# Gathered rows weighed and summed on VectorE instead of ScalarE and GpSimd, with gathers evenly spaced

### Which function is being tuned?

```python
q = (x @ Wq_pk)...                       # two sides, 8 heads, 32 wide
sim = einsum('pbnhd,pkhd->pbnhk', q, pk_keys)       # 64 subkeys a side
scores, idx = top_k(sim, 16)             # the best 16 of each side
score = scores[0][..., :, None] + scores[1][..., None, :]
final_scores, pk_idx = top_k(score, 16)  # the best 16 of 256 pairs
kv_scores = softmax(final_scores)
k = einsum('bnhk,bnhkd->bnhd', kv_scores, keys_table[ind])
v = einsum('bnhk,bnhkd->bnhd', kv_scores, values_table[ind])
# then causal softmax attention over 8 heads with these k and v, and Wo
```

### What was edited?

- The ring has three slots (`RING = 3`).
- Gathers are due every 3 beats over the whole period (192 beats / 64), from -48 to 141. `at_weigh(m)` is 6 beats after the last head's gathers end: 6, 54, 102, 150.
- GpSimd's `sums` and `add_up` are gone, and with them the semaphores `scaled` and `halved`; its program is only gathers.
- ScalarE's `weigh` is gone. Its wait for the softmax weights moves to `keep_dense` of the first dense head.
- VectorE gets a `weigh`: for a head it waits for the 16 gathers, multiplies rows 0 to 3 by their weights in place, then adds rows 4 to 7, 8 to 11 and 12 to 15, weighed, to these four running sums, and adds the four up in two steps, the last into kv. One group of four is due per beat, with a drain behind each group.
- TensorE's wait before `ranks` names the last user of a bank by a general expression. With 96 double steps and 3 banks it gives the same number.

```diff
-RING = 4
+RING = 3
...
-SUMS_AT = SELECT_END + 0.5
-GATHER_AT = SUMS_AT + 7 - BEATS
-GATHER_STEP = (BEATS - 28) / (2 * GATHERED * TOPK)
+GATHER_STEP = BEATS / (2 * GATHERED * TOPK)
+GATHER_AT = -TOPK * GATHER_STEP
+LANES = 4
...
-def at_weigh(m, part):
-
-    return at_gather(m + 1, 0) + 5 + 0.72 * TOPK * GATHER_STEP * part / 4
+def at_weigh(m):
+
+    return at_gather(m + 1, 0) + 6
...
             for q in range(2):
-                own = Pair(2 * it + q + 1, it + q, 1 - q)
-                interleave(sums(Pair(2 * it + q, it, q)), gather(own))
...
+                interleave(gather(Pair(2 * it + q + 1, it + q, 1 - q)))
...
+        def weigh(pair):
+            for m in range(2 * GATHERED):
+                p, h = divmod(m, GATHERED)
+                rows = gath[:, (2 * GATHERED * pair.par + m) % RING, :, :]
+                share = kv_w[pair.par][:, HEADS * p + h, :]
+                yield at_weigh(m)
+                dve.wait_ge(gathered[pair.par][m], 16 * TOPK * pair.half + 16 * TOPK)
+                for k in range(LANES):
+                    V.tensor_scalar(rows[:, k, :], rows[:, k, :], share[:, k:k + 1], None, ALU.mult)
+                V_sync()
+                for first in range(LANES, TOPK, LANES):
+                    yield at_weigh(m) + first / LANES
+                    for k in range(LANES):
+                        V.scalar_tensor_tensor(rows[:, k, :], rows[:, first + k, :], share[:, first + k:first + k + 1],
+                                               rows[:, k, :], ALU.mult, ALU.add)
+                    V_sync()
+                yield at_weigh(m) + TOPK / LANES
+                V.tensor_tensor(rows[:, 0:2, :], rows[:, 0:2, :], rows[:, 2:4, :], ALU.add)
+                V_sync()
+                V.tensor_tensor(kv[pair.par][:, p, :, h, :], rows[:, 0, :].rearrange("t (s c) -> t s c", s=2),
+                                rows[:, 1, :].rearrange("t (s c) -> t s c", s=2), ALU.add).then_inc(summed, 1)
...
         def keep_dense(pair, d):
+            if d == 0:
+                act.wait_ge(kv_w_ready, pair.n + 1)
...
-            if positive(TWOS * pair.n + u - PS_RING + 1):
-                hold(pe, weights_ready, TWOS * pair.n + u - PS_RING + 1)
+            last_user = u - PS_RING if u >= PS_RING else max(k for k in range(TWOS) if k % PS_RING == u) - TWOS
+            if positive(TWOS * pair.n + last_user + 1):
+                hold(pe, weights_ready, TWOS * pair.n + last_user + 1)
```

More of the change, by code:

```diff
@@ L141 @@
               "gap:5 gap_e:3 mix:6 hid:10.5 y:3.5 out")
-SUMS_AT = SELECT_END + 0.5
-GATHER_AT = SUMS_AT + 7 - BEATS
-GATHER_STEP = (BEATS - 28) / (2 * GATHERED * TOPK)
+GATHER_STEP = BEATS / (2 * GATHERED * TOPK)
+GATHER_AT = -TOPK * GATHER_STEP
+LANES = 4
 def mov_slot(d):
     return 2 if DENSE % 2 and d == DENSE - 1 else d % 2
-def at_weigh(m, part):
-    return at_gather(m + 1, 0) + 5 + 0.72 * TOPK * GATHER_STEP * part / 4
+def at_weigh(m):
+    return at_gather(m + 1, 0) + 6
 def at_gather(m, k):
     return GATHER_AT + GATHER_STEP * (TOPK * m + k)
-def at_add(m):
-    return SUMS_AT + 7.5 * m
 def after_dense(d):
@@ L454, in build @@
     gathered = [[sem(f"gathered{p}_{m}") for m in range(2 * GATHERED)] for p in range(2)]
-    scaled = sem("scaled")
-    halved = sem("halved")
     summed = sem("summed")
@@ L664, in gather @@
                     ).then_inc(gathered[pair.par][m], 16)
[L666 to L686, removed]
         interleave(gather(Pair(0, 0, 0)))
@@ L690, in _ @@
             for q in range(2):
-                own = Pair(2 * it + q + 1, it + q, 1 - q)
-                interleave(sums(Pair(2 * it + q, it, q)), gather(own))
-        last = Pair(PAIRS - 1, (PAIRS - 1) // 2, 1)
-        interleave(sums(Pair(PAIRS - 2, (PAIRS - 2) // 2, 0)), gather(last))
-        interleave(sums(last))
+                interleave(gather(Pair(2 * it + q + 1, it + q, 1 - q)))
+        interleave(gather(Pair(PAIRS - 1, (PAIRS - 1) // 2, 1)))
     @block.vector
@@ L1099, in _ @@
         V_sync()
-        over_pairs(dve, front, select, prep, nothing, back, nothing, nothing, nothing)
+        over_pairs(dve, front, select, prep, nothing, back, weigh, nothing, nothing)
     @block.scalar
@@ L1219, in tail, with nothing @@
             keep_dense(pair, DENSE - 1)
[L1221 to L1234, removed]
+        def nothing(pair):
+            return iter(())
         def sums(pair):
@@ L1314, in back @@
             A.preload_act_table_set("natural_log_exp_and_others")
-        over_pairs(act, front, select, prep, tail, back, weigh, sums, dense)
+        over_pairs(act, front, select, prep, tail, back, nothing, sums, dense)
     @block.tensor
```

### Where does the old version spend its time?

How to read it: one execution, slowest core, us unless ns; L and a number is a source line. 1 busy time by engine, 2 the same in 40 slices (tenths; PEclk the granted TensorE clock), 3 DMA queues, 4 the chain that set the end, 5 groups by cost and what they waited for, 6 DMA issues and landing times.

```text
span 12563.4 us, 306871 instructions
## 1 busy us (share of the span) xinstructions
PE 11693.5 (93%) x83744; PEld 9217.1 (73%) x83744; DVE 7596.5 (60%) x34881; ACT 9887.8 (79%) x24019; POOL 5630.3 (45%) x5162
## 2 busy tenths in 40 slices
PE   6999999999999999999999999999999999999998
PEld 4777777777777777777777777777777777777776
DVE  5665666566666666666666666666666666666662
ACT  5877778778787787787877878778778778787786
POOL 3444444444444444444444444444444444444443
PEclk9999999999999999999999999999999999999998
DMA  2333333333333333333333333333333333333332
GB/s 71 93 88 87 92 88 92 87 89 93 86 89 91 88 92 86 90 92 87 89 90 89 91 87 89 91 88 89 90 89 91 88 87 93 88 91 89 89 92 62
DMA packets 612079, 1109.95 MB, mean 88 GB/s; under 512 B 134096, under 2 KB 150992, under 8 KB 610384
## 3 DMA queue, kind: packets, MB, share of 16 engines
q1 hardware_dynamic: 479056, 820.60, 22.7%
q0 software_dynamic: 131072, 268.70, 7.9%
q10 hardware_dynamic: 288, 0.27, 0.0%
HBM read 1084.90 MB, written 4.19 MB: 87 GB/s over the span
## 4 chain that ended last, share of the span: by engine, by line
PE 73%; ACT 20%; issue 5%; DVE 1%; ACTq 1%; POOL 0%; DVEq 0%; POOLq 0%
PE p_d L1455 32%; PE p_s L1433 9%; PE p_s L1442 8%; PE p_g L1398 6%; ACT ew L1184 6%; ACT p_s L1179 5%; ACT gath L1232 3%; PE p_f L1382 2%; PE p_x L1604 2%; PE p_x L1540 2%; ACT prob L1262 2%; PE p_x L1597 2%; PE p_x L1526 1%; PE p_g L1462 1%; PE p_x L1578 1%
## 5 line engine op out<-in xcount | busy, mean ns | idle before, releaser
L1455 PE MATMUL p_d<-ew,tab 128*128 128x256 f32 x24576 | 6841.3, 388 | 53.2 <-ACT dense_t_sb L1190 48.9
L661 POOL DMA_INDIRECT gath<-in_table,idx x4096 | 4240.5, 1035 | 5567.4 <-PE p_d L1455 4431.8
L1179 ACT ACTIVATE p_s<-p_s 128x512 f32<-128x512 f32 x6144 | 3683.0, 599 | 2019.2 <-PE p_s L1433 2005.0
L1455 PEld LDWEIGHTS p_d<-ew,tab 128*128 128x128 f32 x24576 | 4049.6, 191 | 600.2 <-issue 239.4
L1184 ACT ACTIVATE ew<-p_s 128x512 f32<-128x512 f32 x6144 | 3709.1, 604 | 69.7 <-PE p_s L1442 69.7
L1442 PE MATMUL p_s<-mov,piece_sel 128*128 128x256 f16 x12288 | 2360.7, 274 | 209.4 <-ACT p_s L1179 169.7
L1433 PE MATMUL p_s<-mov,rank_sel 128*128 128x256 f16 x12288 | 2364.3, 274 | 38.9 <-issue 38.9
L1433 PEld LDWEIGHTS p_s<-mov,rank_sel 128*128 128x128 f16 x12288 | 1188.2, 99 | 833.4 <-issue 97.3
L675 POOL TENSOR_TENSOR gath<-gath 128x1024 f32<-128x1024 f32 (+2 forms) x768 | 1212.1, 1578 | 1227.4 <-PE p_d L1455 1132.2
L1442 PEld LDWEIGHTS p_s<-mov,piece_sel 128*128 128x128 f16 x12288 | 1140.0, 98 | 565.4 <-issue 425.9
L1232 ACT ACTIVATE gath<-gath,kv_w 128x128 f32<-128x128 f32 x4096 | 1451.9, 418 | 0.0
(11 more groups left out here) (237 smaller groups left out, 12745.8 us busy)
## 6 DMA issues: line engine op xcount, KB each, us to landing
tab<-in_dense_t SPq DMA_DIRECT2D x3072, 256.0 KB
gath<-in_table,idx POOLq DMA_INDIRECT x4096
xin<-in_x SPq DMA_DIRECT2D x64, 128.0 KB, 2.2
out<-h_out SPq DMA_DIRECT2D x64, 64.0 KB, 1.7
row_consts<-in_rows SPq DMA_DIRECT2D x1, 548.0 KB, 4.0
w_sb<-in_w SPq DMA_DIRECT2D x1, 512.0 KB, 5.5
w_sb<-in_w ACTq DMA_DIRECT2D x1, 256.0 KB, 4.2
gath<-in_wqpk_t SPq DMA_DIRECT2D x1, 256.0 KB, 5.3
```

What stands on the lines that cost most here:

```text
L661: G.indirect_dma_start(out=gath[:, slot, k, :], out_offset=None, in_=table[:, :], in_offset=bass.IndirectOffsetOnAxis(ap=idx[pair.par][:, ...
L1179: A.activation(bank[:, :], bank[:, :], ACT.Relu, scale=-STEEP).then_inc(penalty_ready, 1)
L1455: M(p_d[:, 0:2 * T], tab[:, u % TAB_RING, i, :], ew[:, c % EW_RING, :], start=(k == 0), stop=(k == CHUNKS - 1)).then_inc(product_done, 1)
```

### What were the times without the change?

| | |
|---|---|
| Median of 3 runs | 12,568.1 us (12,566.61 to 12,571.1) |
| Profiled execution | 12,565.68 us, its span 12,563.4 us |
| Mean granted TensorE clock | 0.984 of full |
| Busy PE, DVE, ACT, POOL | 11,693.5, 7,596.5, 9,887.8, 5,630.3 us |

### What did the forecast say?

TensorE, busy 93% of the span, with stretches of waiting for ScalarE's queue, was taken as the bound. 1.63 + 0.20 + 0.24 + 0.2 = 2.27 us a pair, 63 times, is 143 us: 12,425 us, range 12,300 to 12,600.

### What happened to the run time?

New time over old: 0.9834, so faster.

The changed kernel takes 12,358.7 us (12,358.2 to 12,360.3, 4 runs) against 12,567.4 us for the kernel before beside it: a ratio of 0.9834, with an interval of 0.9817 to 0.9851. That is 209 us less, where 143 were forecast. It lies in the range, but 16 us under the likeliest case's own range, in what rival A called "more comes back".

What follows compares the result with a forecast made beforehand.

Steps and rivals of the forecast that it cites:

- likeliest case: The whole change: 2.27 us a pair comes back, 12,425 us, with its own range of 12,375 to 12,485; chance 0.50.
- rival A: More comes back, at most the weighing's 339 us on the chain, also through less slow-clock time: below 12,375 us; chance 0.15.
- the sign: Faster by more than 25 us 0.75, within 25 us of no change 0.12, slower by more 0.13.
- ScalarE's relief: ScalarE loses the weighing: 2.98 us a pair comes back, not the 5.26 us that stand on the chain.
- The block at beat 150: VectorE's last block of a pair: 5.7 us against 5.02 us free, so TensorE waits 0.7 us for xh (L1360).
- the fourth stretch: Ahead of the expert layer, 8.63 us: gives back 0.2 us instead of 0.91, ending at 8.4 us.
- Rival D: VectorE's multiply-adds don't overlap, 0.35 us each: a block of 6.9 us, TensorE waits 1.9 us, 12,499 us; chance 0.10.
- four stretches: Places in a pair where ScalarE's weighing stands on the chain, 5.26 us in all; only 2.98 us can come back.
- first stretch: At the first softmax of the attention, 10.25 us: gives back the weighing's 1.63 us, falling to 8.6 us.
- second and third: At the attention's output copy and the second layer's key product: 0.20 and 0.24 us come back.
- room: A stretch's length less TensorE's own work in it, the most it can shrink: 2.53, 0.20, 0.24 and 0.91 us.
- Rival C: Slower: VectorE's block at beat 150, 8.0 us or more, delays xh and TensorE's transpose (L1360); up to 12,650 us; chance 0.13.

Runs made afterwards that it cites:

- e1: Kernel before without ScalarE's weighing (L1232), nothing in its place, rows added up unweighted: 12,307.1 us, ratio 0.9789.
- e2: Kernel before without GpSimd's three halving adds, only the last add of two rows left: 12,572.7 us, ratio 1.000.
- e4: Changed kernel with four ring slots and the old distance of gathers put back: 12,359.5 us.
- e3: Changed kernel with only VectorE's last block moved from beat 150 to 169.5, behind the steps that lead to xh: 12,305.1 us, ratio 0.9788.
- e6: Changed kernel with twelve more multiply-adds, on dead rows, in the first block of each pair (beat 6): 12,360.0 us.
- e9: Kernel before without the 22 of 32 pairs of ScalarE weighings that run outside the four stretches: 12,487.0 us, ratio 0.9930.
- e5: Changed kernel with twelve more multiply-adds, on dead rows, in the last block of each pair (beat 150): 12,676.7 us.

### Why was the prediction right, and where it was not?

**What limits, and the sign:** right. Only ScalarE's relief pays (e1), GpSimd's adds, the spacing, and the ring are worth nothing (e2, e4), TensorE's new wait expression neither (e3 has it and e1 has not, and they end 2 us apart), and of VectorE's four blocks only the one at beat 150 costs (e3, e6).

**The block at beat 150:** right, in size too. Forecast 5.7 us long and 0.7 us of wait; without the top-k steps woven between them, its instructions span some 5.5 us (0.95 + 1.28 + 2.49 + 0.51 + 0.29, start to start), and the fourth stretch lost 0.81 us to it (0.27 in e1, -0.54 here). The stretch itself came out at 9.07 us and not at 8.4, because less relief came with it (below). L1340's wait grew by 37.8 us in all, against 45. The multiply-add is recorded at 0.346 us, within the 0.28 to 0.36 forecast, and within a group the starts are 0.26 us apart in the median; forecast were 0.255. Rival D, no overlap, would have had them 0.35 apart; the rule of the Trainium skill that would make the same of it (VectorE: DVE Perf Modes, The DRAIN you can't avoid) does not hold here for four of them on separate rows; its own section adds that an operation which nothing holds starts earlier.

**The step that failed**, though the time lies in the range, is this: "In one pair in the middle ... I find all of it in four stretches." It looked for the weighing in the chain, and the chain shows it only where TensorE's matmul is seen to wait for ScalarE. Elsewhere TensorE's queue stops at the weight load in front of that matmul, and the profile has no releaser for it. That only time on the chain can be won directly is thus true only as far as the chain can name the wait. Such a place in the kernel before, outside the four stretches: two rows of ScalarE's timeline, the row of the weight load, and the chain of the same stretch (start us, us, what).

```profile
6192.44 0.69 ACT L1232 ACTIVATE gath<-gath,kv_w 128x128 f32<-128x128 f32 x2
...
6193.49 0.58 ACT L1179 ACTIVATE p_s<-p_s 128x512 f32<-128x512 f32 x1
...
6194.19 0.13 PEld L1442 LDWEIGHTS p_s<-mov,piece_sel 128*128 128x128 f16 x2 [0.29 <-issue]
```

```profile
6193.94 0.24 PE p_s L1433 x2
6194.18 0.04 issue
6194.22 0.38 PE p_s L1442 x2
6194.60 0.86 PE p_d L1455 x4
```

A penalty runs behind a pair of weighings and two short steps of a normalisation, the weight load of its exponents idles 0.29 us, and the chain books nearly all of it on TensorE. With the weighings outside the stretches gone (e9), and in the changed kernel too, this matmul comes 0.20 us sooner. It is one of the five of e9: forecast at nothing, they gave 0.96 us a pair, some 61 us in all, against a miss of 66 us. The other 0.2 us outside the stretches lies at the half clock from the expert layer on. Rival A had named the direction; its slow time given back may be that 0.2 us, but its other reasons aren't what the steps show.

**The terms inside the stretches** were off singly and nearly right together, which is luck. ScalarE's relief was put at 1.63, 0.20, 0.24 and 0.91 us, 2.98 in all; e1 shows 1.42, 0.41, 0.78 and 0.27, 2.87. In the first stretch three pairs of weighings stand on the chain with 0.48, 0.57 and 0.58 us; the matmuls behind them came 0.27, 0.58 and 0.58 us sooner, so the first of the three gave only part of its share. In the second and third, TensorE's own work was overstated: every record that was no product was put at 0.109 us, but in the third 12 of the 48 follow each other at 0.043 to 0.056 us in the mean, the short ones of L1388 and L1397 after, so its room was 0.8 and not 0.24. In the fourth the room of 0.91 was there, but other waits stayed. The chain of that stretch in e3, where no block is in the way, still has issue and ScalarE's copies, penalties and exponents in it, and the window under it has TensorE busy 7.70 of 8.35 us:

```profile
by line: PE p_d L1436 51.8%; PE p_s L1414 13.3%; PE p_s L1423 13.1%; issue 8.0%; ACT dense_t_sb L1180 4.6%; ACT p_s L1169 3.1%; PE p_f L1341 2.7%; ACT ew L1174 2.4%; PE p_f L1340 1.3%
```

```profile
6123.45:6131.80 8.35, 7.70 (x49) 1.00 0.40 118
```

**Rival C** did not come, but its mechanism is real: with twelve more multiply-adds (e5) the kernel is slower than before. It put the price at one for one; with stalls of 2.9 us and more it is dearer in many pairs, because part of the matmuls behind them runs at half clock.

**Smaller readings.** GpSimd's busy time was forecast at 4,260 us and is 4,227. ScalarE's fell by 1,041 us, not 1,452: two weighings overlap each other and their neighbours, and 1,041 / 2,048 is 0.51 us a pair of them, the time that they take in the queue. The first stretch is 8.83 us long, forecast 8.6.

### What carries over to other kernels?

A chain of waits finds what an edit can give back only where the wait has a name. Before a gain is bounded by an engine's share of the chain, look at the idle time of the weight loads ahead of the matmuls that need that engine, and count it with the rest. And when work moves to an engine with idle time, what counts is not how much it has but which hand-over comes next behind the new block: three of the four blocks here were free, the fourth cost 0.8 us a pair, and due 19.5 beats later it was free as well.

### What did the runs show of the hardware?

GpSimd's adds had slowed operations of VectorE with two inputs in SBUF. The add that ends the expert layer, before (L1092) and after (L1082):

```profile
L1092 DVE TENSOR_TENSOR h_out<-h,xh 128x128 f32<-128x128 f32 x64 | 152.0, 2375 | 7.7 <-issue 5.2
```

```profile
L1082 DVE TENSOR_TENSOR h_out<-h,xh 128x128 f32<-128x128 f32 x64 | 20.5, 320 | 7.2 <-issue 4.7
```

It is 2.375 us with GpSimd's adds and 0.320 us without, and 0.464 us in e2, where nothing but three of GpSimd's four adds was taken away; the one-hot maps went from 1.486 us (L947) to 1.219 (L915), and to 1.243 in e2. The Trainium skill says that a VectorE instruction with two SBUF inputs contends with a GpSimd instruction that reads SBUF (SBUF — State Buffer, Who interferes with whom), and the trace agrees. The relief paid for part of VectorE's new work: VectorE took on 1,283 us of instructions (the four new groups together) and is busy only 576 us longer.

What a stall costs by TensorE's clock has no fixed price here: nothing behind stalls of up to 0.8 us, up to 1.7 us behind 2.9 to 3.3 us in 29 of 54 pairs, up to 2.7 us behind 3.9 to 4.4 us in 53 of 54.
